# The last four value tiles computed inside attention instead of at the end of projection

**Profile.** One profiled execution on the slowest core, in us unless ns is written; L12 is line 12 of the kernel. 1 busy time (PEld: TensorE's weight loads), 2 busy tenths in 40 slices (PEclk: granted clock), 3 DMA queues, 4 the chain that ended last, 5 costly groups with the idle time before them and its releaser, 6 DMA issues. The chain is left out here.

```text
span 1057.6 us, 21384 instructions
## 1 busy us (share of the span) xinstructions
PE 964.0 (91%) x7727; PEld 551.1 (52%) x7728; DVE 577.9 (55%) x1698; ACT 481.8 (46%) x660; POOL 563.3 (53%) x566
## 2 busy tenths in 40 slices
PE   6989999999969989999999999999949999999926
PEld 3544444444554445444444445775426777777504
DVE  4868888888471128778888887544202222222125
ACT  2448777777542113377777778331101222222100
POOL 3469999999619203599999998300640000000640
PEclk9979999999999999999999999969969999999977
DMA  9573738381012503563434340227220122111322
GB/s 297 201 199 69 213 64 219 61 218 35 22 42 78 181 29 105 175 130 62 111 62 110 62 110 4 83 98 230 90 90 6 60 63 65 60 60 50 92 72 80
DMA packets 87571, 107.33 MB, mean 101 GB/s; under 512 B 10032, under 2 KB 69816, under 8 KB 87480
## 3 DMA queue, kind: packets, MB, share of 16 engines
q1 hardware_dynamic: 77208, 85.91, 29.9%
q0 software_dynamic: 4416, 13.64, 4.0%
q10 hardware_dynamic: 5856, 6.56, 2.0%
HBM read 76.84 MB, written 29.23 MB: 100 GB/s over the span
## 5 line engine op out<-in xcount | busy, mean ns | idle before, releaser
L604 ACT ACTIVATE pT<-ps 128x1024 f32<-128x1024 f32 x256 | 248.4, 1023 | 92.3 <-PE ps L476 92.1
L642 POOL TENSOR_TENSOR xT<-nmax,xT 128x512 f32<-128x512 f32 x192 | 195.6, 1041 | 18.7 <-DVE nmax L544 18.3
L642 POOL TENSOR_TENSOR s<-nmax,s 128x512 f32<-128x512 f32 x192 | 196.3, 1040 | 14.6 <-DVE nmax L544 10.4
L544 DVE CUSTOM_DVE_ANT_0 xT<-ps,bias 128x512 f32<-128x512 f32 x256 | 166.5, 688 | 40.2 <-PE ps L463 37.6
L544 DVE CUSTOM_DVE_ANT_0 s<-ps,bias 128x512 f32<-128x512 f32 x256 | 166.0, 688 | 39.4 <-PE ps L463 38.1
L463 PE MATMUL ps<-ks,qs 97*128 97x512 bf16 (+1 forms) x512 | 160.7, 394 | 6.9 <-DVE nmax L544 3.5
L491 PE MATMUL ps<-pT,vq 128*32 128x512 f32 x1024 | 135.1, 604 | 2.5
L1120 POOL DMA_INDIRECT tok<-slots_out,slot x16 | 15.2, 949 | 202.5 <-DMA slots_out<-y 198.0
L1138 PE MATMUL ps<-xT,sgu 128*128 128x512 f32 (+1 forms) x192 | 90.5, 630 | 24.6 <-DVE h L1391 23.8
L1187 PE MATMUL ps<-gu,xgT 128*128 x312 | 98.8, 460 | 0.7 <-ACT xgT L1270 0.7
L463 PEld LDWEIGHTS ps<-ks,qs 97*128 97x128 bf16 (+1 forms) x512 | 30.6, 98 | 125.1 <-DVE nmax L544 63.3
(11 more groups left out here) (159 smaller groups left out, 1214.9 us busy)
## 6 DMA issues: line engine op xcount, KB each, us to landing
bias<-in_bias SPq DMA_DIRECT2D x16, 1024.0 KB, 6.2
qk_scratch<-parts SPq DMA_DIRECT2D x64, 128.0 KB
qs<-qk_scratch SPq DMA_DIRECT2D x32, 192.0 KB, 3.4
ks<-qk_scratch SPq DMA_DIRECT2D x32, 192.0 KB, 4.0
gu<-in_gate_up SPq DMA_DIRECT2D x8, 704.0 KB, 9.9
slots_in<-zeros POOLq DMA_DIRECT2D x4, 1280.0 KB, 6.5
xg<-slots_in SPq DMA_DIRECT2D x39, 128.0 KB, 2.0
slots_out<-y SPq DMA_DIRECT2D x39, 128.0 KB
```

Of the source, the lines that this page charges most:

```text
L544: nc.vector.tensor_tensor_reduce(at.s[m % 4][:, qt, :], sb.ps[:, ring_bank(tile_place[u - 1 + hg * 64]), :], at.bias[:, j if per_head_bias ...
L604: nc.scalar.activation(at.pT[:, slot(m // HG, m % HG), 2 * half:2 * half + 2, :], sb.ps[:, 2 + 2 * half:4 + 2 * half, :], ACT.Exp).then_in ...
L642: nc.gpsimd.tensor_tensor(s, at.nmax[:, m % 4, qt:qt + 1].to_broadcast([P, S]), s, ALU.subtract).then_inc(pool_less_max, 1)
```

**Old kernel.**

| what | value |
|---|---|
| median of 3 runs | 1064.31 us (1062.5 to 1065.4) |
| profiled execution | 1059.38 us, span 1057.6 us |
| PE busy | 964.0 us (91%) |
| DVE busy | 577.9 us (55%) |
| ACT busy | 481.8 us (46%) |
| POOL busy | 563.3 us (53%) |
| projection to attention, layer 0 and layer 1 | near 58 us and 443 us of the span |

**Task.**

```python
q, k = split_heads(query @ Wq + bq), split_heads(key @ Wk + bk)    # 16 heads of 16
v = split_heads(value @ Wv + bv)                                  # the value tiles
scores = jnp.einsum('bhqd,bhkd->bhqk', q, k) / jnp.sqrt(16) + relative_bias   # layer 1: a mask in place of the bias
attn = jax.nn.softmax(scores, axis=-1)
out = jnp.einsum('bhqk,bhkd->bhqd', attn, v)                      # then @ Wo + bo
```

**Change tried.** The matmuls and the eviction of a value tile become two functions. The projection block keeps value tiles 0 to 3. Tiles 4 to 7 are computed in the attention block: two behind the four score tiles of the first unit, two behind those of the second, into PSUM banks 6, 2, 3 and 4; VectorE evicts each pair behind the bias of that unit, and the first transposes wait until all four are evicted. The buffers `pT` and `s` change places in SBUF.

```diff
+def value_tile(nc, sb, w, v, bank):
+    for i in range(2):
+        t = 2 * v + i
+        for c in range(DC):
+            last = nc.tensor.matmul(sb.ps[:, bank, i * D:(i + 1) * D], w.cT[:, c, t * P:(t + 1) * P], w.v[:, c, :],
+                                    start=(c == 0), stop=(c == DC - 1))
+    return last
+
+def keep_value_tile(nc, sb, w, v, bank):
+    return nc.vector.tensor_tensor(
+        sb.v[:, 2 * v:2 * v + 2, :], sb.ps[:, bank, :].rearrange("p (a d) -> p a d", a=2),
+        w.bv[:, :].unsqueeze(1).to_broadcast([P, 2, D]), ALU.add)
...
 # projection, tensor
-            for v in range(NV // 2, NV):
-                project_v(v)
...
 # projection, vector
-            for v in range(NV // 2, NV):
-                keep_v(v)
...
 # attention
+    LATE_V = [(4, 6), (5, 2), (6, 3), (7, 4)]
...
                 pe.wait_ge(less_max, hg * M + m + 1)
                 pe.wait_ge(pool_less_max, 3 * (hg * M + m + 1))
+                if hg == 0 and m == 0:
+                    pe.wait_ge(late_v_kept, len(LATE_V))
...
             scores(0, 0, range(QT))
+            for v, bank in LATE_V[0:2]:
+                value_tile(nc, sb, w, v, bank).then_inc(late_v, 1)
             scores(0, 1, range(QT))
+            for v, bank in LATE_V[2:4]:
+                value_tile(nc, sb, w, v, bank).then_inc(late_v, 1)
...
+            def keep_late_v(i):
+                v, bank = LATE_V[i]
+                dve.wait_ge(late_v, i + 1)
+                keep_value_tile(nc, sb, w, v, bank).then_inc(late_v_kept, 1)
+
             add_bias(0, 0, range(QT))
+            keep_late_v(0)
+            keep_late_v(1)
             add_bias(0, 1, range(QT))
+            keep_late_v(2)
+            keep_late_v(3)
...
                 buf = buffers(am)
+                at.pT = buf("pT", [P, 2 * HG - 1, QT, S], F32)
                 s01 = buf("s", [P, 2, QT, S], F32)
...
-                at.pT = buf("pT", [P, 2 * HG - 1, QT, S], F32)
```

More of the change, by code:

```diff
@@ L193, in project_v @@
                     pe.wait_ge(ld.v, 32)
[L194 to L202, removed]
+                value_tile(nc, sb, w, v, 4 + v).then_inc(v_done, 1)
             def turn(g):
@@ L309, in keep_v @@
                 dve.wait_ge(v_done, v + 1)
-                nc.vector.tensor_tensor(
-                    sb.v[:, 2 * v:2 * v + 2, :], sb.ps[:, 4 + v % 4, :].rearrange("p (a d) -> p a d", a=2),
-                    w.bv[:, :].unsqueeze(1).to_broadcast([P, 2, D]), ALU.add).then_inc(v_copied, 1)
+                keep_value_tile(nc, sb, w, v, 4 + v).then_inc(v_copied, 1)
             def statistics(b):
@@ L367, in _, with attention_phase @@
             nc.vector.tensor_scalar(w.bo[:, :], w.bo[:, :], sb.gates[:, layer:layer + 1], None, ALU.mult)
-            for v in range(NV // 2, NV):
-                keep_v(v)
-def attention_phase(nc, sem, sb, at, dram, bias_dram, zeroed, tag):
+def attention_phase(nc, sem, sb, w, at, dram, bias_dram, zeroed, tag):
     per_head_bias = bias_dram is not None
@@ L399, in attention_phase @@
     zeros_ready = sem(tag + "zeros_ready")
+    late_v, late_v_kept = sem(tag + "late_v"), sem(tag + "late_v_kept")
+    LATE_V = [(4, 6), (5, 2), (6, 3), (7, 4)]
     GROUPS = H // HG
@@ L1555, in build @@
                 zeroed = sem("zeroed") if layer == 1 else None
-                attention_phase(nc, sem, sb, at, dr, a["bias"] if layer == 0 else None, zeroed, f"a{layer}_")
+                attention_phase(nc, sem, sb, aw, at, dr, a["bias"] if layer == 0 else None, zeroed, f"a{layer}_")
             mem.close()
```

**Estimate beforehand.** TensorE and the barrier between projection and attention were taken as the bound. At full clock 11.6 - 2.8 - 3 gave about 6 us; with 5 us for the clock, +11 us in total: 1075 us, range 1067 to 1082.

**Effect.** Slower: a run takes 0.59% more time than it did.

| | before | after |
|---|---|---|
| median of 17 runs | 1062.98 us (1059.51 to 1068.88) | 1069.31 us (1065.77 to 1075.65) |
| ratio, with its 95% interval | | 1.0059 (1.0042 to 1.0076) |
| profiled execution, span | 1059.38 us, 1057.6 us | 1071.31 us, 1069.6 us |

The kernel is slower by 0.6%, 6.3 us between the medians. The two profiled executions lie 12.0 us apart, more than the medians, since that of before is 3.6 us under its median and that of after 2.0 us over it. So the traces show where time moves, and the medians how much. The forecast had counted from the 1064.31 us of three runs.

What follows compares the result with a forecast made beforehand.

Steps and rivals of the forecast that it cites:

- The start of attention is held by SyncE's queue: Barrier between projection and attention: without the four tiles attention starts 1.1 us earlier in layer 0, 1.7 in layer 1.
- the tiles delay the first transposes: Attention, first scores to first transposes: about 11.3 us instead of 5.5, so 5.8 us more per layer, 11.6 in both.
- The idle gap costs clock: First pair of tiles after TensorE idles before attention: 1.2 GHz instead of 2.4, 5 us taken for both layers.
- Layer 0 gives back 2.5 to 3 us in its first four turns: Layer 0 attention, first to fourth transposes: about 10 us instead of 12.4, so 2.5 to 3 us return.
- The strongest way to the other side: Attention: tiles fill waits, clock recovers sooner, 1061.5 us; no own chance, faster by over 0.3% 0.07, within 0.3% 0.11.
- A second rival: Before attention: TensorE's idle time and the low clock after it are the main cost; posed after the result, no chance.

**Why the prediction held in direction and range, and was too high by 6 us.**

The main cause of the 6.3 us: four value tiles per layer, 7.07 us of matmuls, left a place where they held up the start of attention by only about 1.2 us per layer, and went to one where their full time stands in TensorE's order ahead of the first transposes; by the totals, the clock that they bring up gives about half of it back. Three measurements show it, each as a ratio to before, which took 1068.12 us beside the runs and 1062.98 beside the changed kernel. Without these tiles in either place the kernel took 1067.48 us (ratio 0.9994, 0.9971 to 1.0018), though it does 14.1 us less work: where they stood they were nearly free. Against that kernel the changed one, which has them in attention, is 0.65% slower (1.0059 against 0.9994), 6.9 us, give or take 3.1. With their matmuls issued twice inside attention it took 1088.15 us (ratio 1.0198), 14.8 us over the changed kernel by the two ratios, give or take 3.7, for 14.1 us of matmuls: of a second set nothing is seen to be given back.

The forecast was 1075 us, range 1067 to 1082, slower with 0.82; measured were 1069.31 us and 1.0059. Of the distance of 5.7 us, 1.3 come from the time of before, counted as 1064.31 us and measured as 1062.98; the change itself was forecast as 11 us and measured as 6.3. Its steps:

- *The start of attention is held by SyncE's queue, so it moves by 1.1 us in layer 0 and 1.7 in layer 1.* The mechanism was right, the price of the release was not. In layer 0 the first scores came 6.99 us after the last query matmul in place of 8.10: 1.11 us, as forecast, but by two errors that cancel. From SyncE's last issue to the first scores it takes 0.94 us, in the changed kernel, without the tiles and with them doubled; I had counted the 0.5 us that lie behind VectorE's last eviction. With 0.94 us the forecast's own times give 0.64 us; the rest came because SyncE ended its issues 6.05 us behind the queries and not 6.5 as before. In layer 1 it was 7.99 in place of 8.11, 0.12 us, as SyncE's issues ran late in that execution (two loads took 0.98 and 1.21 us, against 0.81 and 0.62 before). The 1.7 us were too much in any case: without the late tiles layer 1 gave 8.11 - 6.94 = 1.17 us, about the 1.7 less the 0.5 by which the release costs more. Moving three of the stores to ScalarE brought the start 0.5 to 0.8 us nearer, which supports that SyncE holds it, and no more than that, since ScalarE came as late in layer 0 and a load of the keys ended the wait in layer 1.
- *At full clock the tiles delay the first transposes by 5.8 us per layer.* Measured 5.86 and 5.87, with the tiles computed once more in the gap so that the clock stayed up (11.39 and 11.42 us from the first scores to the first transposes against 5.53 and 5.55).
- *The idle gap costs clock, 5 us in both layers.* Measured 1.34 + 2.69 = 4.0 us, the difference of the changed kernel's 12.73 and 14.11 us from these 11.39 and 11.42. The first pair took 4.58 and 5.92 us in place of 3.62. This is what the Trainium skill says in "TensorE: Matmul & The Clock Gate", section "What's actually happening": the throttled state is the default and activity releases it. The trace agrees: granted clock 0.50 at 56 to 60 us after 7 us of idling, 1.00 at 64 to 68 after the first pair of tiles.
- *Layer 0 gives back 2.5 to 3 us in its first four turns.* This is the step that failed, in size and in where it applies. From the first to the fifth transposes it gave back 15.81 - 11.79 = 4.0 us in layer 0, and layer 1, for which I counted nothing, 13.54 - 11.80 = 1.7 us: 5.8 in all. (In the forecast's own measure, first to fourth transposes, layer 0 took 8.4 us, where about 10 were expected and 12.4 were seen before.) Before, TensorE reached its ramp with a clock of 0.50 (32 transposes in 1.97 us, 1.22 at full clock) and in layer 0 with a load still under way. The ramp took 11.8 us in every run that had the value tiles right ahead of it and the full clock with them, and 19.2 and 15.3 us in the one without any, at 0.50 for most of it and in layer 0 with a load that came 1.39 us late. How the 4.0 us of layer 0 split between clock and load was not measured. I had charged the clock to the moved tiles and not credited them with what they do for the work behind them.

With the measured sizes the stretch gives: delay at full clock 11.7, clock in the gap 4.0, start -1.2, ramp -5.8, together 8.8 us in the profiled executions. The forecast's terms were 11.6, 5, -2.8 and -3: the ramp (2.8 us) and the clock in the gap (1.0 us) made the forecast too slow, the start (1.6 us) made it too quick. Without the late issues of SyncE in layer 1 the 8.8 would be 1.0 less. That is near the upper end of what the interval of the ratio allows (4.5 to 8.1 us). Why the medians lie only 6.3 us apart was not measured; the profiled execution of before was a quick one (1059.38 us against a median of 1062.98), and a usual one may lose more to the clock in its ramp.

The strongest way to the other side had been that the tiles fill waits of the ramp and feed the clock, 1061.5 us. One half of that argument is real: the clock recovered sooner. The other half is not, as the doubled tiles cost their full time. A second rival, that the idle gap's low clock is the whole cause, falls with the gap filled: with the tiles computed once more in the gap the clock is never low in the stretch, and the kernel still took 1071.61 us, 1.0033 (1.0013 to 1.0054) of before.

**What to carry to other kernels.**

Before work is moved across a barrier, look up for each engine when its last instruction, the issue of a DMA included, is done: work of the busiest engine that lies in the shadow of another's queue is nearly free where it is, and stands with its full time in the way once it is put in front of a stage that this engine bounds. If the work runs on TensorE, it also changes the granted clock, which here gave about half of that time back: ask both what the idle gap costs in clock and what dense matmuls directly ahead of a thin stage give back, since the two have opposite signs and here were nearly as large (4.0 and 5.8 us). To shorten such a hand-over, the queue that holds the barrier has to be shortened first.

**What the runs showed of the hardware that was not expected.**

- Without the value tiles the granted clock was 0.50 in every window from 56 to 80 us, the first 22 us of attention in layer 0, though TensorE was busy 3.91 of 4 us at 76 to 80 us. The mean granted clock of that execution was 0.932, against 0.948 of the changed kernel. Its ramps took 5.2 us more than before's in both layers (34.51 against 29.35), more than the 2.3 us that its earlier starts gained.
- From SyncE's last issue to TensorE's first matmul behind the barrier it took 0.94 us in three kernels and both layers; from TensorE's own last matmul, where that was last, 0.45 us; from VectorE's last eviction, in layer 0 of before, 0.47 us.
- Stores that SyncE issued while ScalarE issued stores too took longer: four in 3.35 us in layer 0 and in 2.65 in layer 1, where SyncE alone sent one about every 0.61 us. The Trainium skill states in "DMA: Bandwidth & Descriptors", section "Issuing engines are not separate DMA queues", that issuing from several engines only saves the time of the issuing sequencer. Here this saving was what was wanted, and 0.5 us of the expected 1.2 came in layer 0.
